# The negated row maxima of a windowed attention as 16 rows of 64 queries instead of 32 rows of 32

## The chip, the cores and the metric

One core of one Trainium2 chip. The metric is the device time of one execution of the kernel in microseconds, as the median of several runs. Five engines work side by side, each through its own queue in order: TensorE (PE, with its weight loads PEld), VectorE (DVE), ScalarE (ACT), GpSimd (POOL) and SyncE (SP), which issues the DMAs. They wait for one another through semaphores.

## The reference

Input x has 8 batches of 512 tokens with 128 features. It is normalised to xn (layer norm without weights), and then

```
s = windowed_attention(xn)          # 16 heads of 8 features, each query sees itself and the 63 keys before it
g = silu(mixture_of_experts(xn))    # 16 experts, top 4 in the 2 best of 4 groups, and one shared expert
out = x + s * g
```

In the attention, scores are q.k / sqrt(8), a softmax runs over the 64 keys of the window, and the weighted values go through Wo. A softmax is computed here with the usual shift: the row maximum of each query and head is subtracted ahead of the exponential.

## The kernel before, in words

Up to some 248 us the kernel normalises the tokens, runs the mixture of experts for all batches and writes q, k and v, split into bf16 parts, to DRAM (the first stage). Then the attention runs in 64 steps, one for each block of 64 queries of all 16 heads (8 batches of 8 blocks). TensorE's, VectorE's and ScalarE's code for the steps is written out for the first batch (8 steps), stands once as the body of a loop over the other seven batches, and ends with a tail. The order of each engine is the order in which `step` (TensorE L1282, VectorE L1018) calls its parts; nothing reorders it.

A step of block j makes two banks of scores, one for each half of the heads (`HALVES` = 2, 8 heads or positions a half). A bank has 128 partitions, the keys of a window of two blocks, and 512 columns, 8 heads by 64 queries. So keys lie on partitions, and the maximum over the keys of a query is a maximum across partitions. The parts around the change are these:

1. TensorE, `scores` (L1209): a mask matmul (L1218) and 8 matmuls of 64 columns (L1220) into each of the two banks. There are four such banks, so scores of block j wait for the exponentials of block j-2.
2. VectorE, `row_max` (L961), once for each bank: a reduction with a 32x32 transpose (L967). It takes each group of 32 columns, which is half the queries of one head, and reduces over the keys of each quarter of the partitions. The result `mx` has 128 partitions (4 quarters of keys by 32 queries) and 16 columns a bank, 32 in all: column 2n + h is half h of the queries of head n.
3. TensorE, `max_transpose` (L1224): a transpose of `mx` to 32 rows of 128 columns in the bank `ps_mx` (L1227).
4. VectorE, `minus_max` (L971): the maximum over the four quarters, negated, 32x32 (L974); `max_high` (L977): its copy as bf16 (L980); `max_low` (L982): what the copy lost, as a second bf16 part (L984). Both parts go to `nm`, the first at partition 0, the second at partition 32 (`LO_ROW`).
5. TensorE, `shift` (L1229): matmuls that add the negated maxima to the scores in the banks. The weights are a slice of the constant `head_row`, a matrix with ones in the row of one head and half (and in the row of its second part), which spreads this row of `nm` over all 128 keys. One matmul covers 32 columns, so there are 16 a bank (L1234).
6. ScalarE, `probabilities` (L675): an exponential for each bank (L680), as soon as that bank's shift is done, and a cast to f16 (L687). POOL makes the low part (L538), and TensorE multiplies with the values (`values`, L1238) three blocks later.

VectorE's order in one step is: two row maxima; `denominator` (L991) and `value_sum` (L995) of the block three before; `minus_max`; `normalise` (L1002) of that earlier block; `max_high`; then in turn the gate product (L1010) or the residual sum (L1015) of an earlier tile; `max_low`. TensorE's is: scores of this block, values of the block three before, shift of the block before, an output projection or back transpose, the transpose of an earlier output (L1258), and the transpose of this block's maxima. `minus_max` waits for that transpose (`mxt_ok`), `shift` for `max_low` (`nm_ok`).

The constant `head_row` is built by POOL in the first stage, in four pieces of one memset (L443) and two selects (L446) each, between the low parts of the experts' hidden values (`low_part`, L498). A few matmuls with `head_row` as weights keep TensorE running in the first and last steps (`idle_while`, L1277); their result isn't used.

Of the kernel before, what the change touches and what calls it, by code (L numbers as in the profile page):

```python
# [17 lines left out]
P = 128  # L18
BATCH, SEQ, D = 8, 512, 128
HEADS, HD, WINDOW = 16, 8, 64  # L20
# [16 lines left out]
BLK = WINDOW  # L37
BLOCKS = SEQ // BLK
HALVES = 2
HB = BLOCKS * HALVES  # L40
POS = HEADS // HALVES
HALF_ROWS = 2 * HEADS
# [15 lines left out]
LO_ROW = 32  # L58
SBANKS = 4
# [7 lines left out]
def build(nc, x, wq, wk, wv, wo, gate_k, gate_b, w_gate, w_up, w_down, sw_gate, sw_up, sw_down, out):  # L67
    f32, f32r = mybir.dt.float32, mybir.dt.float32r
    bf16, f16 = mybir.dt.bfloat16, mybir.dt.float16
# [6 lines left out]
    with ctx:  # L76
        def sb(name, shape, dt):
            return ctx.enter_context(nc.sbuf_tensor(name, shape, dt))

        def sem(name):  # L80
            return ctx.enter_context(nc.semaphore(name))

        def wait(eng, s, v):

            if isinstance(v, int) and v <= 0:
                return
            eng.wait_ge(s, v)
# [17 lines left out]
        ident = sb("ident", [P, P], f32)  # L105
# [4 lines left out]
        mask_t = sb("mask_t", [P, 2 * BLK], bf16)  # L110
        mask_first = sb("mask_first", [P, 2 * BLK], bf16)
        ident_q = sb("ident_q", [P, POS, BLK], bf16)
        head_row = sb("head_row", [P, HALF_ROWS, P], bf16)
        expert_row = sb("expert_row", [2 * CPART + EXPERTS, ROUTED, P], bf16)
        expert_at = sb("expert_at", [2 * CPART + EXPERTS, EXPERTS], bf16)
        tri_g = sb("tri_g", [P, GROUPS, GROUPS], f32)
# [45 lines left out]

        v_win = [sb(f"v_win{u}", [P, 2, UNIT_BLOCKS // 2, HEADS * VC], bf16) for u in range(2)]
        mx = [sb(f"mx{p}", [P, HALF_ROWS], f32) for p in range(2)]
        nm = [sb(f"nm{p}", [P, BLK // 2], bf16) for p in range(2)]

        prob = sil + hid[0:2]
        p_hi, p_lo = ([work[:, at + p * SEQ // 2:at + (p + 1) * SEQ // 2].bitcast(f16) for p in range(PBUFS)]
# [11 lines left out]

        ps_s, ps_pv, ps_o, ps_mx = bank[0:SBANKS], bank[4:6], bank[6], bank[7]
        o_rec = [ps[:, HEADS * VC:HEADS * VC + HEADS] for ps in ps_pv]
        nm_f = ps_mx[0:HALF_ROWS, 2 * P:2 * P + BLK // 2]


        x_in = [sem(f"x_in{b}") for b in range(BATCH)]
# [23 lines left out]
        score_ok, mx_ok, mxt_ok, nmf_ok, nmhi_ok, nm_ok, shift_ok = (sem(n) for n in  # L210
            ("score_ok", "mx_ok", "mxt_ok", "nmf_ok", "nmhi_ok", "nm_ok", "shift_ok"))
# [182 lines left out]
        def _(pool):  # L394
            steps = [0]

            def then(ins):

                steps[0] += 1
                ins.then_inc(pool_step, 1)  # L400
                pool.wait_ge(pool_step, steps[0])
# [7 lines left out]
                                         pattern=[[1, GROUPS], [-1, GROUPS]], channel_multiplier=0))  # L409
# [5 lines left out]
            for n in range(PARTS):  # L415
                rows = expert_at[n * CPART:n * CPART + EXPERTS, :]
                last = nc.gpsimd.affine_select(out=rows, in_=rows, compare_op=ALU.not_equal, fill=1.0, base=0,
                                               pattern=[[-1, EXPERTS]], channel_multiplier=1)
# [20 lines left out]
            PIECES = 4  # L439

            def rows_of_halves(n):
                cols = slice(n * HALF_ROWS // PIECES, (n + 1) * HALF_ROWS // PIECES)
                then(nc.gpsimd.memset(head_row[:, cols, :].rearrange("r h k -> r (h k)").bitcast(f32), 0.0))  # L443
                for lead in (0, LO_ROW):
                    rows = head_row[lead:lead + HALF_ROWS, cols, :]
                    then(nc.gpsimd.affine_select(out=rows, in_=rows, compare_op=ALU.not_equal, fill=1.0, base=-cols.start,  # L446
                                                 pattern=[[-1, HALF_ROWS // PIECES], [0, P]], channel_multiplier=1))

            def window_masks():
                then(nc.gpsimd.memset(mask_t[:, :], 0.0))  # L450
# [13 lines left out]
            def pass2_constants(c):  # L464

                b, f = divmod(c, CHUNKS)
                if b == 2 and f % 2 == 0 and f // 2 < PIECES:
                    rows_of_halves(f // 2)
                if b == 3 and f == 0:
                    window_masks()  # L470
                if b == 4 and f == 0:
                    then(nc.gpsimd.memset(k_stack[0].rearrange("r h t -> r (h t)").bitcast(f32), 0.0))
                if b == 4 and f in (4, 8):
                    pool.wait_ge(c3_ok, len(ROUTE_GROUPS))
                    nc.gpsimd.memset(q_stack[f // 8][:, :, :].rearrange("r h t -> r (h t)").bitcast(f32), 0.0).then_inc(zero_ok, 1)
# [235 lines left out]
        def _(dve):  # L711
# [259 lines left out]
            def minus_max(j):  # L971
                wait(dve, nm_ok, j)
                dve.wait_ge(mxt_ok, j + 1)
                nc.vector.tensor_reduce(nm_f[:, :], ps_mx[0:HALF_ROWS, 0:P].rearrange("h (c q) -> h q c", c=4),  # L974
                                        AX.X, ALU.max, negate=True).then_inc(nmf_ok, 1)

            def max_high(j, k):  # L977
                dve.wait_ge(nmf_ok, j + 1)
                wait(dve, shift_ok, HALVES * (j - 1))
                nc.vector.tensor_copy(nm[k % 2][0:HALF_ROWS, :], nm_f[:, :]).then_inc(nmhi_ok, 1)  # L980

            def max_low(j, k):  # L982
                dve.wait_ge(nmhi_ok, j + 1)
                nc.vector.tensor_tensor(nm[k % 2][LO_ROW:LO_ROW + HALF_ROWS, :], nm_f[:, :], nm[k % 2][0:HALF_ROWS, :],  # L984
                                        ALU.subtract).then_inc(nm_ok, 1)

            def denominator(j, p):
# [65 lines left out]
        def _(pe):  # L1053
            mm = nc.tensor.matmul
# [169 lines left out]
            def max_transpose(j, k):  # L1224
                pe.wait_ge(mx_ok, HALVES * (j + 1))
                wait(pe, nmf_ok, j)
                nc.tensor.transpose(ps_mx[0:HALF_ROWS, 0:P], mx[k % 2][:, :], ident[:, :]).then_inc(mxt_ok, 1)  # L1227

            def shift(j, k):  # L1229
                pe.wait_ge(nm_ok, j + 1)  # L1230
                for h in range(HALVES):
                    for row in range(2 * POS):
                        cols = slice(row * BLK // 2, (row + 1) * BLK // 2)
                        last = mm(ps_s[(k * HALVES + h) % SBANKS][:, cols], head_row[:, h * 2 * POS + row, :], nm[k % 2][:, :],  # L1234
                                  start=False, stop=True, skip_group_check=True)
                    last.then_inc(shift_ok, 1)

# [99 lines left out]
```

## Time and profile before

| what | value |
|---|---|
| three runs | 450.7, 449.38, 451.44 us; median 450.7 |
| profiled execution | 449.67 us, of which 448.0 lie between its first and last instruction (the span) |
| granted TensorE clock, mean | 0.970 of full speed |
| busy in the span | PE 416.5 us (93%), DVE 347.2 (78%), POOL 309.3 (69%), ACT 294.2 (66%) |
| shift matmuls (L1234) | 2048, 62.1 us busy, mean of one 177 ns |
| score matmuls of 64 columns (L1220) | mean of one 193 ns |
| row maxima (L967) | 128, 84.1 us busy |
| chain that ended last, by engine | PE 47%, DVE 33%, issue 12%, POOL 4% |

The span is the time from the first instruction to the last, so the profiled execution is 1.7 us longer than its span. Busy shares are means over stages with different limits: the first stage up to some 248 us and the attention behind it are to be read apart. TensorE's instructions overlap and their ends are modelled, so its busy time alone doesn't say that it is the limit. In the rows below, a bracket at the end of a line of the timeline is the time that the engine sat idle ahead of this instruction and what released it.

### The profile page before, as it was taken

Reading aid. Unit: us, or ns where it says so; the run is one execution under the profiler, and the core shown is the slowest. Engines: PE = TensorE matmul, PEld = TensorE weight load, DVE = VectorE, ACT = ScalarE, POOL = GpSimd, SP = SyncE. Lnnn points to the kernel's source line nnn. Section 1 sums busy time; section 2 is a strip of 40 time slices with the busy share of each in tenths; the row PEclk is TensorE's granted clock in tenths of the full one; section 3 lists DMA queues with packets and bytes.
Section 4 is the critical chain, followed back from the end, with each engine's and each line's share of the span. In section 5 each row is a group of like instructions: output and inputs, shape, how many; then the busy total and the mean of one; then the engine's idle time right before and its main releaser. Section 6 shows DMA issues by size and latency. Waiting matters only on the chain.

```text
span 448.0 us, 15687 instructions
## 1 busy us (share of the span) xinstructions
PE 416.5 (93%) x5567; PEld 330.6 (74%) x5567; DVE 347.2 (78%) x929; ACT 294.2 (66%) x622; POOL 309.3 (69%) x286
## 2 busy tenths in 40 slices
PE   6999899997894999999999989799999999999996
PEld 5987677775663777777777677588787878787873
DVE  6587766579897465656656689789999999999993
ACT  3442556543533666666575588688888888888883
POOL 3205978796943688757676678668787887878783
PEclk9679999999996999999999999989999999999999
DMA  8830212110001356556995266548483838383600
GB/s 197 208 74 0 72 52 79 47 45 0 0 1 51 99 151 184 163 159 195 214 272 164 45 120 113 106 104 151 93 156 86 161 79 166 78 172 76 122 12 26
DMA packets 57313, 48.09 MB, mean 107 GB/s; under 512 B 14400, under 2 KB 53696, under 8 KB 55744
## 3 DMA queue, kind: packets, MB, share of 16 engines
q1 hardware_dynamic: 57280, 47.68, 45.8%
q8 instruction: 18, 0.29, 0.3%
q14 instruction: 15, 0.12, 0.1%
HBM read 24.85 MB, written 22.81 MB: 106 GB/s over the span
## 4 chain that ended last, share of the span: by engine, by line
PE 47%; DVE 33%; issue 12%; POOL 4%; DVEq 2%; ACT 1%; DMA 1%; POOLq 0%; ACTq 0%
PE bank L1058 11%; PE bank L1060 11%; PE bank L1059 11%; DVE mx L967 10%; DVE o_sum L995 3%; PE bank L1077 2%; PE bank L1157 2%; PE bank L1234 2%; DVE o_norm L1002 2%; DVE nm L984 2%; DVE bank L991 2%; POOL h_lo L502 2%; PE bank L1218 2%; DVE bank L974 2%; DVE sil L923 1%
## 5 line engine op out<-in xcount | busy, mean ns | idle before, releaser
L502 POOL TENSOR_TENSOR h_lo<-hid,h_hi 128x512 fp32r<-128x512 f32 x72 | 93.8, 1307 | 70.8 <-ACT h_hi L651 48.0
L538 POOL TENSOR_TENSOR work<-sil,work 128x512 f16<-128x512 f32 x64 | 72.9, 1160 | 23.3 <-PE bank L1253 12.2
L538 POOL TENSOR_TENSOR work<-hid,work 128x512 f16<-128x512 f32 x64 | 72.8, 1159 | 21.7 <-PE bank L1253 17.5
L967 DVE TRANSPOSE_TENSOR_REDUCE mx<-bank 128x16 f32<-128x512 f32 x128 | 84.1, 695 | 4.7 <-PE bank L1220 1.8
L923 DVE TENSOR_TENSOR sil<-sil,bank 128x512 f32<-128x512 f32 x64 | 43.9, 685 | 44.2 <-PE bank L1060 34.3
L646 ACT ACTIVATE sil<-bank 128x512 f32<-128x512 f32 x72 | 43.0, 598 | 41.8 <-PE bank L1060 41.2
L1234 PE MATMUL bank<-nm,head_row 128*128 128x32 bf16 x2048 | 62.1, 177 | 4.2 <-issue 4.1
L1234 PEld LDWEIGHTS bank<-nm,head_row 128*128 128x128 bf16 x2048 | 55.9, 96 | 6.1 <-issue 4.3
L651 ACT CAST h_hi<-hid 128x512 fp32r<-128x512 f32 x72 | 44.2, 614 | 23.8 <-DVE hid L926 23.0
L926 DVE TENSOR_TENSOR hid<-sil,bank 128x512 f32<-128x512 f32 x64 | 44.0, 687 | 4.0 <-PE bank L1157 1.8
L1218 PE MATMUL bank<-ident_q,mask_t 128*128 128x512 bf16 x112 | 43.0, 384 | 0.6 <-ACT sil L680 0.4
L680 ACT ACTIVATE hid<-bank 128x512 f32<-128x512 f32 x64 | 34.7, 595 | 13.1 <-PE bank L1234 13.0
L680 ACT ACTIVATE sil<-bank 128x512 f32<-128x512 f32 x64 | 34.8, 595 | 12.4 <-PE bank L1234 12.3
L1058 PE MATMUL bank<-h_hi,dn_hi 128*128 128x512 f32 x72 | 36.2, 503 | 2.2 <-POOL h_lo L502 2.1
L1252 PE MATMUL bank<-v_win,work 128*128 128x50 bf16 x512 | 35.4, 185 | 1.8 <-POOL work L538 1.2
L687 ACT CAST work<-hid 128x512 f16<-128x512 f32 x64 | 36.5, 617 | 0.8
L687 ACT CAST work<-sil 128x512 f16<-128x512 f32 x64 | 36.4, 617 | 0.8
L1253 PE MATMUL bank<-v_win,work 128*128 128x50 bf16 x512 | 35.1, 184 | 0.0
L1252 PEld LDWEIGHTS bank<-v_win,work 128*128 128x128 f16 x512 | 29.7, 96 | 3.1 <-ACT work L697 2.3
L995 DVE TENSOR_REDUCE o_sum<-bank 128x128 f32<-128x384 f32 x64 | 31.7, 495 | 0.0
L1253 PEld LDWEIGHTS bank<-v_win,work 128*128 128x128 f16 x512 | 29.6, 96 | 0.0
L697 ACT COPY work<-bank 64x64 f32<-64x64 f32 x128 | 26.0, 203 | 4.2 <-PE bank L1258 3.5
(213 smaller groups left out, 1085.8 us busy)
## 6 DMA issues: line engine op xcount, KB each, us to landing
v_win<-v_scr SPq DMA_DIRECT2D x16, 400.0 KB, 3.2
q_stack<-q_scr SPq DMA_DIRECT2D x16, 384.0 KB, 7.4
k_stack<-k_scr SPq DMA_DIRECT2D x8, 480.0 KB, 5.7
shared<-k_scr SPq DMA_DIRECT2D x8, 480.0 KB, 5.7
v_scr<-v_tok SPq DMA_DIRECT2D x8, 400.0 KB, 2.5
q_scr<-qk_part SPq DMA_DIRECT2D x16, 192.0 KB, 2.4
x_all<-in_L_attn_x SPq DMA_DIRECT2D x8, 256.0 KB, 3.5
q_scr<-qk_part SPq DMA_DIRECT2D x16, 128.0 KB, 2.3
```

What stands on the lines that cost most here:

```text
L502: nc.gpsimd.tensor_tensor(h_lo[h][:, :], hid[h][:, :], h_hi[h][:, :].bitcast(f32), ALU.subtract).then_inc(hlo_ok, 1)
L538: nc.gpsimd.tensor_tensor(p_lo[k], prob[k][:, :], p_hi[k], ALU.subtract).then_inc(plo_ok, 1)
L680: nc.scalar.activation(prob[at][:, :], ps_s[at][:, :], ACT.Exp).then_inc(prob_ok, 1)
L687: nc.scalar.copy(p_hi[at], prob[at][:, :]).then_inc(phi_ok, 1)
L967: nc.vector.tensor_reduce(mx[k % 2][:, h * 2 * POS:(h + 1) * 2 * POS], ps_s[(k * HALVES + h) % SBANKS][:, :].rearrange("p (n q) -> p n q", ...
L1058: mm(dst, a_hi, b_hi, start=start, stop=False)
L1059: mm(dst, a_hi, b_lo, start=False, stop=False)
L1060: return mm(dst, a_lo, b_hi, start=False, stop=stop)
L1218: mm(dst[:, :], mask[:, :], ident_q[:, :, :].rearrange("r h q -> r (h q)"), start=True, stop=True)
L1234: last = mm(ps_s[(k * HALVES + h) % SBANKS][:, cols], head_row[:, h * 2 * POS + row, :], nm[k % 2][:, :], start=False, stop=True, skip_gro ...
L1252: mm(dst, p_hi[at][:, cols], v, start=True, stop=False)
L1253: last = mm(dst, p_lo[at][:, cols], v, start=False, stop=True)
```

## The change

`mx` is made as before. It is now transposed in two pieces, the even columns (the first 32 queries of each head) and the odd ones, each to 16 rows of 128 columns, side by side in the same bank. The negated maximum is so laid out as 16 rows, one a head, of 64 queries. The copy and the remainder follow this shape, and `shift` takes one matmul of 64 columns for each head, 8 a bank. `head_row` needs a matrix for each head only, 16 instead of 32, and is half as wide; its four pieces are half as large. Its ones lie in 16 rows at partition 0 and 16 at partition 32.

```diff
-        head_row = sb("head_row", [P, HALF_ROWS, P], bf16)
+        head_row = sb("head_row", [P, HEADS, P], bf16)
...
-        nm = [sb(f"nm{p}", [P, BLK // 2], bf16) for p in range(2)]
+        nm = [sb(f"nm{p}", [P, BLK], bf16) for p in range(2)]
...
-        nm_f = ps_mx[0:HALF_ROWS, 2 * P:2 * P + BLK // 2]
+        nm_f = ps_mx[0:HEADS, 2 * P:2 * P + BLK]
...
             def rows_of_halves(n):
-                cols = slice(n * HALF_ROWS // PIECES, (n + 1) * HALF_ROWS // PIECES)
+                cols = slice(n * HEADS // PIECES, (n + 1) * HEADS // PIECES)
...
-                    rows = head_row[lead:lead + HALF_ROWS, cols, :]
+                    rows = head_row[lead:lead + HEADS, cols, :]
...
-                                                 pattern=[[-1, HALF_ROWS // PIECES], [0, P]], channel_multiplier=1))
+                                                 pattern=[[-1, HEADS // PIECES], [0, P]], channel_multiplier=1))
...
-                nc.vector.tensor_reduce(nm_f[:, :], ps_mx[0:HALF_ROWS, 0:P].rearrange("h (c q) -> h q c", c=4),
+                nc.vector.tensor_reduce(nm_f.rearrange("n (h q) -> n h q", h=2), ps_mx[0:HEADS, 0:2 * P].rearrange("n (h c q) -> n h q c", h=2, c=4),
                                         AX.X, ALU.max, negate=True).then_inc(nmf_ok, 1)
...
-                nc.vector.tensor_copy(nm[k % 2][0:HALF_ROWS, :], nm_f[:, :]).then_inc(nmhi_ok, 1)
+                nc.vector.tensor_copy(nm[k % 2][0:HEADS, :], nm_f).then_inc(nmhi_ok, 1)
...
-                nc.vector.tensor_tensor(nm[k % 2][LO_ROW:LO_ROW + HALF_ROWS, :], nm_f[:, :], nm[k % 2][0:HALF_ROWS, :],
+                nc.vector.tensor_tensor(nm[k % 2][LO_ROW:LO_ROW + HEADS, :], nm_f, nm[k % 2][0:HEADS, :],
                                         ALU.subtract).then_inc(nm_ok, 1)
...
-                nc.tensor.transpose(ps_mx[0:HALF_ROWS, 0:P], mx[k % 2][:, :], ident[:, :]).then_inc(mxt_ok, 1)
+                both = mx[k % 2][:, :].rearrange("p (n h) -> p h n", h=2)
+                for h in range(2):
+                    last = nc.tensor.transpose(ps_mx[0:HEADS, h * P:(h + 1) * P], both[:, h, :], ident[:, :])
+                last.then_inc(mxt_ok, 1)
...
-                    for row in range(2 * POS):
-                        cols = slice(row * BLK // 2, (row + 1) * BLK // 2)
-                        last = mm(ps_s[(k * HALVES + h) % SBANKS][:, cols], head_row[:, h * 2 * POS + row, :], nm[k % 2][:, :],
+                    for row in range(POS):
+                        cols = slice(row * BLK, (row + 1) * BLK)
+                        last = mm(ps_s[(k * HALVES + h) % SBANKS][:, cols], head_row[:, h * POS + row, :], nm[k % 2][:, :],
                                   start=False, stop=True, skip_group_check=True)
                     last.then_inc(shift_ok, 1)
```

## Rows read from the trace of the kernel before

**Rows 1.** Stretches (us): length; busy per engine (instructions); granted clock; DMA share; GB/s.

```profile
93.00:141.00 48.00, 37.59 (x159) 26.17 (x157) 44.91 (x79) 20.23 (x36) 33.11 (x37) 0.96 0.00 1
...
296.00:436.00 140.00, 135.00 (x3368) 111.52 (x3365) 135.71 (x440) 122.45 (x293) 110.89 (x98) 1.00 0.58 113
```

**Rows 2.** Timeline of one step: start, us, engine, line, operation, out<-in, count.

```profile
360.16 0.28 PE L1227 MATMUL bank<-ident,mx 128*32 128x128 f32 x1
360.18 0.49 DVE L995 TENSOR_REDUCE o_sum<-bank 128x128 f32<-128x384 f32 x1
...
360.50 0.40 PE L1220 MATMUL bank<-q_stack,shared 128*128 128x64 bf16 x8
360.59 0.27 DVE L974 TENSOR_REDUCE bank<-bank 32x32 f32<-32x128 f32 x1
...
360.78 0.26 DVE L1002 TENSOR_TENSOR o_norm<-o_sum,bank 128x128 f32<-128x128 f32 x1
...
360.97 0.17 DVE L980 CAST nm<-bank 32x32 bf16<-32x32 f32 x1
361.08 0.29 DVE L1015 TENSOR_TENSOR work<-bank,x_all 128x128 f32<-128x128 f32 x1
...
361.40 0.18 DVE L984 TENSOR_TENSOR nm<-bank,nm 32x32 bf16<-32x32 f32 x1
...
361.61 1.31 DVE L967 TRANSPOSE_TENSOR_REDUCE mx<-bank 128x16 f32<-128x512 f32 x2
...
361.64 0.96 PE L1234 MATMUL bank<-nm,head_row 128*128 128x32 bf16 x32
```

**Rows 3.** Waits, 296 to 430 us: who waited for whom: us, times, longest.

```profile
PEld bank L1227 <- DVE mx L967: 11.2, 40, 0.4
```

**Rows 4.** VectorE's groups, 299 to 437 us: busy us, mean ns, idle before.

```profile
L995 DVE TENSOR_REDUCE o_sum<-bank 128x128 f32<-128x384 f32 x49 | 24.3, 496 | 0.0
L974 DVE TENSOR_REDUCE bank<-bank 32x32 f32<-32x128 f32 x48 | 13.1, 273 | 0.0
...
L984 DVE TENSOR_TENSOR nm<-bank,nm 32x32 bf16<-32x32 f32 x48 | 8.7, 180 | 1.5
```

**Rows 5.** Waits from 257 to 296 us.

```profile
DVE bank L974 <- PE bank L1227: 4.8, 4, 2.4
...
PE bank L1234 <- issue: 4.1, 3, 2.7
```

**Rows 6.** Timeline of TensorE in the first stage: four token transposes.

```profile
60.58 0.61 PE L1091 MATMUL bank<-ident,x_norm 128*128 128x128 f32 x4
```

**Rows 7.** VectorE's groups by shape, 100 to 146 us.

```profile
L806 DVE TENSOR_REDUCE q_stack<-q_stack 128x64 f32<-128x256 f32 x1 | 0.4, 419 | 0.0
...
L784 DVE TENSOR_TENSOR q_stack<-q_stack 128x64 f32<-128x64 f32 x1 | 0.2, 226 | 0.0
```

**Rows 8.** Timeline of the first attention steps: transpose of the maxima and reduction behind it.

```profile
249.96 0.28 PE L1227 MATMUL bank<-ident,mx 128*32 128x128 f32 x1 [0.17 <-DVE mx L967]
...
250.28 0.29 DVE L974 TENSOR_REDUCE bank<-bank 32x32 f32<-32x128 f32 x1 [0.38 <-PE bank L1227]
...
255.27 0.27 PE L1227 MATMUL bank<-ident,mx 128*32 128x128 f32 x1
...
255.65 0.29 DVE L974 TENSOR_REDUCE bank<-bank 32x32 f32<-32x128 f32 x1 [0.78 <-PE bank L1227]
```

**Rows 9.** POOL's groups, 84 to 146 us.

```profile
L446 POOL TENSOR_SCALAR_AFFINE_SELECT head_row<-head_row 32x1024 bf16<-32x1024 bf16 x8 | 8.7, 1084 | 1.2 <-POOL head_row L443 0.3
...
L459 POOL TENSOR_SCALAR_AFFINE_SELECT ident_q<-ident_q 128x512 bf16<-128x512 bf16 x1 | 0.7, 665 | 0.1
```

**Rows 10.** Timeline of POOL and VectorE beside the building of `head_row`.

```profile
101.87 2.31 POOL L446 TENSOR_SCALAR_AFFINE_SELECT head_row<-head_row 32x1024 bf16<-32x1024 bf16 x2
...
103.29 0.97 DVE L791 TENSOR_TENSOR q_stack<-q_stack 128x64 f32<-128x64 f32 x1
...
116.96 0.69 DVE L923 TENSOR_TENSOR sil<-sil,bank 128x512 f32<-128x512 f32 x1 [0.85 <-POOL h_lo L502]
```

## The prediction, written before the changed kernel ran

> **What bounds the kernel now.** I read the busy time by stage first, then one step in order of time, then the waits of the same stretch. In the stretch from 296 to 436 us VectorE is busy 135.7 of 140 us and TensorE 135.0 [rows 1], so the shares alone don't decide. The step does: the reader is to follow VectorE from its value sum at 360.18 to the next pair of row maxima at 361.61 and see that each instruction starts before the end of the one ahead of it or within 0.03 us behind it, without a wait [rows 2]. TensorE, in the same step, sits idle in front of the transpose of the maxima until VectorE's second row maximum is done; the waits add this up to 11.2 us in 40 steps, 0.28 us each [rows 3]. Nothing on VectorE waits in return. So in this stretch VectorE sets the pace, 48 reductions in the 138 us from 299 to 437, 2.88 us a step [rows 4], and TensorE has 0.28 us to spare.
>
> Two other stretches matter. In steps 0 to 2 of the attention stage VectorE has no value sums yet, and the path runs over TensorE's shift, the first exponential and the next scores. From 257 to 296 us VectorE does wait, four times and 4.8 us in all, for the transpose of the maxima [rows 5]; TensorE itself stood still 4.1 us in the shift, with nothing that the profile shows to release it [rows 5], in the first passes through its step code. I count 61 of the 64 steps (all but the first three) as paced by VectorE.
>
> **The change part by part.**
>
> *The shift.* 32 matmuls of 32 columns take 0.96 us, one of them 0.18 (its mean stands in the table): (0.96 - 0.18)/31 = 25 ns from start to start. Eight score matmuls of 64 columns take 0.40 us, one 0.19: 0.21/7 = 30 ns [rows 2]. 16 of these are 0.48 us against 0.81: 0.33 us less of TensorE a step. The Trainium skill, "TensorE: Matmul & The Clock Gate", section "Back-to-back issue gap", puts 1 to 64 columns at one price of about 25 ns; the 30 ns of the 64-column row is above it. By the page the saving would be 0.41 us, and the forecast would not change, as TensorE waits either way.
>
> *The transposes.* Two instead of one. Four token transposes of 128x128 take 0.61 us, one 0.28 [rows 2, 6]: 0.33/3 = 0.11 us each beyond the first. TensorE's balance is -0.33 + 0.11 = -0.22 us a step, which only makes its wait longer.
>
> *VectorE's three small instructions.* Their partitions fall from 32 to 16 and their columns double. Lanes run side by side (128x128 for the product takes 0.26 us and 32x128 for the reduction 0.27 [rows 2]), so the columns count.
> - The reduction reads 256 columns instead of 128. It takes 273 ns now; the value sum reads 384 in 496 [rows 4]. In between, 256 columns give 273 + (496 - 273)/2 = 384 ns, +0.11; a reduction of 256 columns from SBUF took 419 [rows 7], +0.15. I take +0.12, near the interpolation, which has the same source.
> - The copy to bf16 grows from 32 to 64 columns. The instruction behind it starts 0.11 us after it, while it still runs (360.97, 361.08 [rows 2]), so between 0 and +0.03; I take 0.015.
> - The subtraction grows likewise. From 180 ns at 32 columns [rows 4] to 260 at 128 [rows 2] is 0.8 ns a column, and 64 columns took 226 elsewhere [rows 7]: +0.03 to +0.045; I take 0.035. It and the row maximum behind it start only at the end of the instruction ahead (361.37 to 361.40, 361.58 to 361.61 [rows 2]), so this counts in full.
>
> Sum 0.17 us a step (0.14 to 0.225). The Trainium skill, "VectorE: DVE Perf Modes", section "The TRN2 errata", gives 120 cycles plus one a column at 0.96 GHz for a PSUM source: 258 ns for today's reduction against the 273 of the row, so it agrees nearly. By its slope the three would add 0.13 + 0.03 + 0.03 = 0.20 us, and the forecast would be 1.8 us higher.
>
> *The new wait.* The reduction waits for both transposes. Behind it in VectorE's queue stand the normalisation, the copy, the gate or residual, the subtraction and the next row maxima, so all of a stall counts. Today a transpose that starts at 360.16 is answered by a reduction at 360.59, 0.43 us later, and all of it is covered by the value sum that VectorE runs meanwhile [rows 2]. Without that cover the answer came 0.32 us (249.96 to 250.28) and 0.38 us (255.27 to 255.65) after its start [rows 8]. The slack is thus 0.05 to 0.11 us and the second transpose takes 0.11: a stall of 0 to 0.06. I take 0.03.
>
> Together 0.20 us a step (0.14 to 0.285); times 61 this is **+12.2 us** (8.5 to 17.4).
>
> *The rows of constants on POOL.* Built in four pieces, each of one memset and two selects of 1084 ns over 1024 columns; after, 512 columns. A select of 512 columns took 665 ns [rows 9]: 2 x 0.42 = 0.84 us a piece less, and the memset, whose price I don't count, halves besides. POOL's low parts are queued behind. The fourth piece ends just ahead of the low part for which VectorE then sits idle 0.85 us (at 116.96); and VectorE's 64-column instruction at 103.29 takes 0.97 us [rows 10] where the same shape took 0.23 [rows 7], and ends with the third piece's select (101.87 + 2.31 = 104.18 against 104.26 [rows 10]). VectorE is busy 44.9 of the 48 us from 93 to 141 against TensorE's 37.6 [rows 1], so it sets the pace there and both come through: -0.85 - 0.7 = **-1.5 us** (0 to -2.5, as other instructions there are slow beside POOL too).
>
> *First and last steps.* Half the shift releases the first exponential: 15 x 25 + 180 = 555 ns against 7 x 30 + 190 = 400, so 0.15 us earlier in the three first steps and once at the end: **-0.6 us** (0 to -1).
>
> *The code.* Each step issues 70 matmuls with 70 loads now, 55 with 55 after. If TensorE's unexplained pauses of 4.8 us are its instructions arriving late, a fifth less code saves about a fifth: **-1.0 us** (-2.4 to +2, as the breaks move).
>
> Sum: +12.2 - 1.5 - 0.6 - 1.0 = +9.1. The profiled execution took 449.67 us (span 448.0), which gives 458.8. The median of the three runs shown is 450.7, 1.0 above it, so I expect 459.8 as the median.
>
> **The rivals.**
> - *TensorE sets the pace* (not slower). The Trainium skill, "Perfetto Trace Analysis", section "Optimizing Tensor Performance", says larger matmuls are more efficient than smaller ones; taken as the rule for this kernel, the change is a gain. On rows: -0.22 x 61 = -13.4 and -1.5 - 0.6 - 1.0 give 449.7 + 1.0 - 16.5 = 434 us. For it: 135.0 busy of 140. Against it: TensorE's 0.28 us of waiting in each step [rows 3], and its busy time counts overlapping ends. It would decide only if VectorE's growth stayed below zero.
> - *The growth hides* (no change). If the three instructions are bound by a fixed cost of issue, their columns are free and only the stall of 0.03 and a little remain: 0.05 x 61 - 3.1 = 0, so 450.7. For it: starts 0.11 to 0.19 us apart while the records overlap. Against it: the value sum's own start to start (0.41 us for 384 columns) against the reduction's (0.19 for 128) [rows 2], which already grows by 0.86 ns a column.
> - *The second transpose is exposed in full* (slower still). If its result comes late by the whole 0.11 us, as where TensorE reaches the pair late behind the transpose of the outputs, the step grows by 0.28: 17.1 - 3.1 = 14, so 464.7. For it: a slack no larger than 0.11. Against it: in most steps TensorE stands ready ahead of time.
>
> That the edit doesn't halve the matmuls can't be: their number is written in the code.
>
> **How the numbers follow.** Forecast 0.74, TensorE 0.06, hidden growth 0.09, full exposure 0.11. What a measurement here can tell from no change is 0.5%, 2.3 us. Forecast and full exposure both lie above that: slower 0.85; hidden growth is the same: 0.09; TensorE is faster: 0.06. The forecast's own terms reach from 453 (all at their low ends: 8.5 - 2.5 - 1 - 2.4 = +2.6) to 467 (the stall at 0.06, so 0.23 x 61 = 14.0, no gain from constants and start, and +2 of code). That leaves out the cases at 434 and 450.7 (0.15) and holds the one at 464.7, so the range is 453 to 467.
>
> **What would show it.** Right: VectorE still without gaps from 296 to 436, the step at 3.08 us, the reduction near 0.39, the subtraction near 0.215, a gap ahead of the reduction of at most 0.06; TensorE's wait for the row maxima near 0.28 + 0.22 + 0.20 = 0.7 us a step; the shift's 16 matmuls in about 0.64 us; the selects near 0.67 and the gap at 117 gone. Wrong: row maxima that wait for scores (TensorE paces), a step of 2.9 us or less (growth hidden), a reduction that waits 0.1 us for the transposes in each step (exposure), or a start of the stage at 248 us that moves by several us.

## The result, and the profile after

The changed kernel took 454.35 us (median of six runs, 453.2 to 454.98), the kernel before 450.38 beside it (six runs, 447.92 to 452.08): a ratio of 1.009, 95% interval 1.0063 to 1.0117. It is slower by 4.0 us. The forecast was 459.8, 9.1 us slower than before; the direction came out, the size didn't: less than half of the forecast rise. The profiled execution took 454.77 us (span 453.1), 5.1 more than the one before, and the rest of this section goes by these two profiles.

First the page of the kernel after: TensorE's busy time fell from 416.5 to 402.9 us, and the shift went from 2048 matmuls and 62.1 us to 1024 and 40.8.

```profile
span 453.1 us, 13703 instructions
...
PE 402.9 (89%) x4543; PEld 314.9 (70%) x4607; DVE 356.5 (79%) x929; ACT 294.1 (65%) x622; POOL 304.6 (67%) x286
...
L1237 PE MATMUL bank<-nm,head_row 128*128 128x64 bf16 x1024 | 40.8, 193 | 1.7 <-DVE nm L984 0.7
```

The stretches of [rows 1], after (length; busy per engine; clock; DMA share; GB/s). In the second, TensorE lost 17 us of 135, and VectorE is busy 136.2 of 140 as before: the engine that paced has not changed, it only gets through fewer steps in the same time.

```profile
93.00:141.00 48.00, 39.72 (x173) 29.33 (x171) 43.22 (x80) 21.20 (x37) 30.59 (x37) 0.95 0.00 1
296.00:436.00 140.00, 118.31 (x2455) 93.63 (x2501) 136.20 (x413) 114.89 (x275) 103.31 (x92) 1.00 0.57 112
```

One step after, against [rows 2] (start, us, engine, line). Each VectorE instruction still starts before the one ahead of it ends, or within 0.03 us behind it. From the reduction's start to the next instruction it is 0.34 us, where it was 0.19; for the copy 0.13 (0.11), for the subtraction 0.24 (0.21). The reduction starts 0.42 us after the value sum, as before (0.41), and 0.43 after the first transpose, as before: two transposes are covered as one was.

```profile
360.32 0.39 PE L1229 MATMUL bank<-ident,mx 128*16 128x128 f32 x2 [0.45 <-DVE mx L967]
360.33 0.49 DVE L995 TENSOR_REDUCE o_sum<-bank 128x128 f32<-128x384 f32 x1
...
360.75 0.42 DVE L974 TENSOR_REDUCE bank<-bank 16x64 f32<-16x256 f32 x1
...
361.09 0.27 DVE L1002 TENSOR_TENSOR o_norm<-o_sum,bank 128x128 f32<-128x128 f32 x1
...
361.29 0.20 DVE L980 CAST nm<-bank 16x64 bf16<-16x64 f32 x1
...
361.42 0.27 DVE L1015 TENSOR_TENSOR work<-bank,x_all 128x128 f32<-128x128 f32 x1
...
361.72 0.21 DVE L984 TENSOR_TENSOR nm<-bank,nm 16x64 bf16<-16x64 f32 x1
...
361.96 1.31 DVE L967 TRANSPOSE_TENSOR_REDUCE mx<-bank 128x16 f32<-128x512 f32 x2
...
361.99 0.64 PE L1237 MATMUL bank<-nm,head_row 128*128 128x64 bf16 x16
```

VectorE's groups from 299 to 437 us (busy us, mean ns), against [rows 4], and TensorE's wait for the maxima from 296 to 430 us, against [rows 3]: 25.9 us in 43 steps, 0.60 a step, where it was 0.28.

```profile
L974 DVE TENSOR_REDUCE bank<-bank 16x64 f32<-16x256 f32 x45 | 18.9, 421 | 0.0
...
L984 DVE TENSOR_TENSOR nm<-bank,nm 16x64 bf16<-16x64 f32 x45 | 9.6, 214 | 1.4
L980 DVE CAST nm<-bank 16x64 bf16<-16x64 f32 x45 | 9.3, 206 | 0.0
```

```profile
PEld bank L1229 <- DVE mx L967: 25.9, 43, 0.7
```

Where the 5.1 us come from is read off the starts of the row maxima (L967), 64 steps numbered from 0, in the timelines of both kernels:

| stretch | before | after | difference |
|---|---|---|---|
| up to the first row maximum | 248.59 | 246.70 | -1.9 |
| steps 0 to 3 | 7.80 | 8.38 | +0.6 |
| steps 3 to 16 | 41.92 | 39.45 | -2.5 |
| steps 16 to 63 | 135.28 (2.878 a step) | 144.12 (3.066) | +8.8 |
| behind it | 14.41 | 14.45 | 0.0 |

The row of steps 3 to 16 stands out. Each of these steps does more on VectorE, as in the row below it, and yet they are quicker. Before, steps 6, 13 and 14 took 4.19, 5.28 and 3.88 us; after, none of these 13 steps took more than 3.2. The pauses of TensorE of [rows 5] (4.1 us in the shift, and VectorE's 4.8 of waiting behind them) have no counterpart after: the waits from 257 to 296 us have neither a row of VectorE waiting for the transposes nor one of the shift behind "issue".

### The profile page after: what moved, and what is told of

Read it like the earlier page. It is cut to its first block, busy times and chain, and to the rows that moved or that the text cites. A ratio compares the mean times of both kernels' runs of the same rounds, so it can differ in the third digit from the quotient of the medians.

```text
span 453.1 us, 13703 instructions
## 1 busy us (share of the span) xinstructions
PE 402.9 (89%) x4543; PEld 314.9 (70%) x4607; DVE 356.5 (79%) x929; ACT 294.1 (65%) x622; POOL 304.6 (67%) x286
## 4 chain that ended last, share of the span: by engine, by line
PE 39%; DVE 38%; issue 16%; POOL 3%; DVEq 2%; ACT 1%; DMA 1%; POOLq 0%; ACTq 0%
DVE mx L967 11%; PE bank L1058 11%; PE bank L1060 11%; PE bank L1059 11%; DVE o_sum L995 5%; PE bank L1077 2%; DVE o_norm L1002 2%; PE bank L1157 2%; DVE bank L991 2%; DVE nm L984 2%; DVE sil L923 2%; DVE hid L926 2%; DVE nm L980 1%; POOL h_lo L502 1%; DVE work L1010 1%
## 5 line engine op out<-in xcount | busy, mean ns | idle before, releaser
L967 DVE TRANSPOSE_TENSOR_REDUCE mx<-bank 128x16 f32<-128x512 f32 x128 | 84.1, 695 | 4.6 <-PE bank L1220 2.7
L1229 PE MATMUL bank<-ident,mx 128*16 128x128 f32 x128 | 25.2, 278 | 23.9 <-DVE mx L967 23.9
L1237 PE MATMUL bank<-nm,head_row 128*128 128x64 bf16 x1024 | 40.8, 193 | 1.7 <-DVE nm L984 0.7
L1237 PEld LDWEIGHTS bank<-nm,head_row 128*128 128x128 bf16 x1024 | 33.6, 98 | 7.3 <-DVE nm L984 2.5
L1255 PE MATMUL bank<-v_win,work 128*128 128x50 bf16 x512 | 34.9, 184 | 1.7 <-POOL work L538 1.5
L1256 PE MATMUL bank<-v_win,work 128*128 128x50 bf16 x512 | 34.6, 183 | 0.0
L1229 PEld LDWEIGHTS bank<-ident,mx 128*16 128x16 f32 x128 | 7.2, 99 | 38.8 <-DVE mx L967 38.8
```

The source lines that it names most:

```text
L967: nc.vector.tensor_reduce(mx[k % 2][:, h * 2 * POS:(h + 1) * 2 * POS], ps_s[(k * HALVES + h) % SBANKS][:, :].rearrange("p (n q) -> p n q", ...
L1255: mm(dst, p_hi[at][:, cols], v, start=True, stop=False)
L1256: last = mm(dst, p_lo[at][:, cols], v, start=False, stop=True)
```

## Experiments

Two questions are open: why the pauses went, and whether VectorE's columns, the second transpose and the constant cost what the prediction says. The theory for the first (A in the expectations) is the prediction's own term "the code", but larger: TensorE's instructions arrive late in the first pass through its code, and less code ends it. The rival is that the pauses come from something else that the change moved, such as the times of the loads or the start of the stage.

The trace of before has more on this than the prediction used. Here is its timeline (start, us, engine, line): the shift of one step stops after 8 of its 32 matmuls and goes on 2.68 us later, released by nothing; VectorE's reduction then waits 2.36 us.

```profile
286.16 0.35 PE L1234 MATMUL bank<-nm,head_row 128*128 128x32 bf16 x8
...
289.20 0.76 PE L1234 MATMUL bank<-nm,head_row 128*128 128x32 bf16 x24 [2.68 <-issue]
...
290.38 0.29 DVE L974 TENSOR_REDUCE bank<-bank 32x32 f32<-32x128 f32 x1 [2.36 <-PE bank L1227]
```

And the DMA view of before (queue: packets, MB, share of 16 engines; a packet counts where it starts, with its whole time), from 245 to 300 us, then from 286.0 to 286.2:

```profile
q8 instruction: 8, 0.13, 1.2%
```

```profile
q8 instruction: 1, 0.02, 58.3%
```

Eight packets of 16 KB (0.13 MB) come over an instruction queue, q8. One of them starts as TensorE is about to stop, takes 1.87 us (0.583 of 16 engines over 0.2 us, if it is one engine's), and TensorE goes on 1.3 us after its end. This isn't chance: in the five traces that have pauses of TensorE of more than 0.5 us behind "issue" in this stretch (before, and e1, e5, e6 and e7 below), each of the nine pauses ended 1.3 to 1.5 us after the end of such a packet. From 300 to 430 us, in the later passes of the loop, the view of before has no packet of this queue, and TensorE has no such pause. A second instruction queue, q14, has four packets of 8 KB from 245 to 300 us in every kernel here, whatever TensorE's code. After the change q8 has six packets from 245 to 300 us:

```profile
q8 instruction: 6, 0.10, 0.8%
```

The Trainium skill, "Runtime: NRT & Kernel Launch", section "Instruction fetch mechanics", says that an engine's sequencer fetches code in blocks of 16 KiB over a DMA queue of its own, at a cost that is mostly hidden. The packets of q8 here have that size; that the cost is hidden holds for five of the eight, but not for the three behind which the shift of before stood still (4.1 us in [rows 5]).

The long pause costs more than its own length. TensorE stood for 2.68 us and then ran without a gap, at first still at a granted clock of 1.00; from 291.1 us the granted clock was 0.50 (1.2 of 2.4 GHz) for 3.4 us (columns as in [rows 1]):

```profile
291.20:294.40 3.20, 3.20 (x63) 2.80 (x60) 2.24 (x6) 2.43 (x6) 2.28 (x2) 0.50 0.36 92
```

The two matmuls of the output projection took 0.77 us in this stretch, where they take 0.47 at the full clock, and VectorE waited another 0.92 us for the transpose of the maxima in step 14. The four traces with a pause of more than 2 us (before, e1, e5, e6) have such a fall behind it, of 3.4 to 6.8 us. The six others, the kernel after among them, keep the full clock from 150 us to the end of the steps.

**e1_shift_32: the change, with 32 shift matmuls of 32 columns again.** VectorE, the transposes and the constant stay as in the kernel after; only TensorE's code is about as long as before.

```diff
-                    for row in range(POS):
-                        cols = slice(row * BLK, (row + 1) * BLK)
-                        last = mm(..., head_row[:, h * POS + row, :], nm[k % 2][:, :],
+                    for row in range(2 * POS):
+                        cols = slice(row * BLK // 2, (row + 1) * BLK // 2)
+                        part = slice(row % 2 * BLK // 2, (row % 2 + 1) * BLK // 2)
+                        last = mm(..., head_row[:, h * POS + row // 2, :], nm[k % 2][:, part],
```

> The changed kernel, but with two shift matmuls of 32 columns for each head again (32 a step, as in the kernel before). Theory A (VectorE paces the steps, and TensorE's pauses between 257 and 296 us come from the amount of its code): the step stays at 3.07 us, TensorE's wait for the row maxima shrinks by 0.33 us a step, and the pauses come back, so VectorE waits 3 to 5 us between 257 and 296 us: 457 to 459 us. Rival B (the pauses hang on where the code lies, or on chance): none come back, 454 to 455 us. Rival C (TensorE paces): 0.33 us x 61 more, 474 us.

Measured: 458.74 us (six runs, 453.42 to 459.31), before beside it 450.16; ratio 1.0156 (1.0113 to 1.0199). Steps 3 to 16 took 44.95 us, 5.5 more than after; steps 16 to 63 took 144.11, the same as after. In its DMA view (245 to 300 us), its timeline and its waits (299 to 430 us):

```profile
q8 instruction: 8, 0.13, 1.1%
```

```profile
287.92 0.22 PE L1257 MATMUL bank<-v_win,work 128*128 128x50 bf16 x1 [4.20 <-issue]
```

```profile
PEld bank L1229 <- DVE mx L967: 10.4, 37, 0.4
```

Eight packets again, and again a pause, now of 4.2 us and among the matmuls of the values. The steady steps don't care: TensorE's wait only shrinks from 0.60 to 0.28 us a step. So the halving of the shift is worth nothing there, and is worth the pauses. Only the execution of 458.97 us has a trace. One of the six took 453.42 us, as the kernel after does, so the pause is probably not there in every execution.

**e2_half_shift: before, with every second shift matmul left out.** Half the code of the shift goes, VectorE and the constant stay. So that the exponentials stay in range without half of the shift, the scores are scaled by 0.05.

```diff
-                    for row in range(2 * POS):
+                    for row in range(0, 2 * POS, 2):
...
-                                         scale=HD ** -0.5 if n == 0 else 1.0).then_inc(part1_ok[n], 1)
+                                         scale=0.05 * HD ** -0.5 if n == 0 else 1.0).then_inc(part1_ok[n], 1)
...
```

> The kernel before, with 16 of the 32 shift matmuls of a step left out (half of the queries are not shifted, and the scores are scaled by 0.05 so that their exponentials stay finite). Nothing else of TensorE, and nothing of VectorE, is changed. Theory A: the step stays at 2.88 us from 296 us on, the pauses of 4.8 us go: 445 to 447 us. Rival B (position or chance): they stay, 449 to 451 us. Rival C (TensorE paces): 16 x 25 ns x 61 = 24 us less, 426 us.

Measured: 444.27 us (443.53 to 445.2), ratio 0.9871 (0.9846 to 0.9896). The queue's row and the wait (245 to 300, and 296 to 430 us):

```profile
q8 instruction: 6, 0.10, 0.8%
```

```profile
PEld bank L1227 <- DVE mx L967: 30.4, 47, 0.8
```

Steps 3 to 16 took 36.46 us instead of 41.92, steps 16 to 63 135.10 instead of 135.28. TensorE's saving by itself is thus worth 5.9 us (450.16 - 444.27), and nearly all of it lies in the first passes. The start of the stage isn't what makes or ends the pauses: the first row maximum came at 248.55 us here, without them, and at 248.59 in before, with them.

**e4_small_loads: before, with key and query loads of one head of 16 from the second batch on.** TensorE's code is that of before to the last instruction; only the loads that run beside it are small. The other 15 heads keep the keys and queries of the batch before.

```diff
-                sp.dma_start(k_stack[u][0:ROWS, :, :], drop(unit_of(k_scr, b, u))).then_inc(stack_in[u], 16)
-                sp.dma_start(q_stack[u][0:ROWS, :, :], drop(unit_of(q_scr, b, u))).then_inc(stack_in[u], 16)
+                n = HEADS if used is None else 1
+                sp.dma_start(k_stack[u][0:ROWS, 0:n, :], drop(unit_of(k_scr, b, u))[:, 0:n, :]).then_inc(stack_in[u], 16)
+                sp.dma_start(q_stack[u][0:ROWS, 0:n, :], drop(unit_of(q_scr, b, u))[:, 0:n, :]).then_inc(stack_in[u], 16)
```

> The kernel before, with the loads of keys and queries cut to one of 16 heads from the second batch on (the other heads keep the values of the batch before), so the DMA queues are nearly free from 257 us on; TensorE's and VectorE's code is the same. If TensorE's pauses are its code arriving late because the loads are in its way, they go: 445 to 447 us. If its code arrives late by itself, or the pauses hang on where the code lies: they stay, 449 to 451 us.

Measured: 445.13 us (444.8 to 446.79), ratio 0.9891 (0.9865 to 0.9916). Eight packets, as its code is that of before, and no pause: steps 3 to 16 took 37.14 us. The reason shows in when the packets come. The DMA view from 279 to 286 us, first of before, then of e4 (the last row: an issue, its KB, the us to landing):

```profile
q1 hardware_dynamic: 291, 1.28, 91.9%
...
k_stack<-k_scr SPq DMA_DIRECT2D x1, 480.0 KB, 5.6
```

```profile
q1 hardware_dynamic: 386, 0.43, 18.3%
q8 instruction: 1, 0.02, 0.9%
...
k_stack<-k_scr SPq DMA_DIRECT2D x1, 30.0 KB, 1.9
```

In before the 16 engines are 92% busy with loads and no instruction packet starts in these 7 us. The sixth packet since 245 starts at 286.0 there, and between 280 and 281 in e4; the fifth started at 278.7 and 276.3. So code that is late behind loads is what stops TensorE, and a change of either, of the amount of code or of the loads, ends the pauses: 444.3 and 445.1.

e4 also prices them. From step 3 to 16 it differs from before in steps 6, 11, 13 and 14 alone, by 1.00, 0.30, 2.46 and 1.02 us, together 4.8 us; the other steps agree within 0.01. e2 is another 1.0 us shorter than e4 up to step 16, in steps 2, 3, 4 and 6 (0.33, 0.08, 0.18 and 0.40 us). There TensorE runs without a pause in e4, and VectorE still waits for its transpose in steps 2, 4 and 6: in these few steps the time of the shift itself counts.

**e9_after_small_loads: the change, with the same small loads.** If the loads cost anything else, the kernel after should gain too; if they only hold up the code, it has nothing left to gain. The edit is that of e4.

> The changed kernel, with the loads of keys and queries cut to one of 16 heads from the second batch on, as was done to the kernel before. Theory A (the loads cost the kernel before only by holding up TensorE's code, and the smaller code isn't held up): no change beyond 1 us, 453.5 to 455 us, where the kernel before gained 5.0. If the loads also slow other things (a port, memory), 3 to 5 us less, 449.5 to 451.5 us.

Measured: 454.06 us (452.56 to 454.59), against 454.35 of the kernel after. The kernels before beside the two took 451.17 and 450.38, so small loads are worth 0.3 to 1.1 us after the change, where they are worth 5.0 before it. In the profiles the steps gain nothing: steps 3 to 63 took 183.55 us in e9 and 183.57 in the kernel after. Code comes later beside the full loads there too: the fourth packet since 245 starts at 277.3 to 277.5 us in the kernel after and at 274.9 to 275.1 in e9, whose stage started only 0.6 us earlier. But TensorE doesn't come to a stop. The number of packets from 245 to 300 us follows TensorE's code and nothing else: eight in the kernels with 32 shift matmuls a step (before, e1, e4, and e5 and e6 below), six in those with 16 (after, e2, e9, and e3 and e7 below).

**e5_vector_only: before, with VectorE's three instructions over twice the columns.** The reduction reads its 128 columns twice, the copy and the subtraction cover 64; one transpose and 32 shift matmuls remain.

```diff
-        nm_f = ps_mx[0:HALF_ROWS, 2 * P:2 * P + BLK // 2]
+        nm_f = ps_mx[0:HALF_ROWS, 2 * P:2 * P + BLK]
...
-                nc.vector.tensor_reduce(nm_f[:, :], ps_mx[0:HALF_ROWS, 0:P].rearrange("h (c q) -> h q c", c=4),
+                nc.vector.tensor_reduce(nm_f.rearrange("h (r q) -> h r q", r=2), ps_mx[0:HALF_ROWS, 0:P].rearrange("h (c q) -> h q c", c=4).unsqueeze(1).to_broadcast([HALF_ROWS, 2, BLK // 2, 4]),
...
```

> The kernel before, with VectorE's reduction, copy and subtraction over twice the columns (the same 128 columns are read twice, the second half of the result is not used); one transpose, 32 shift matmuls and the wide constant as before. Theory A: 0.19 us a step x 61 = 11.6 us more, and no gain in the first stage; with the pauses as they are 461 to 463 us. If the pauses shrink because TensorE runs its code more slowly, 457 to 459 us. Rival (the columns are free): 450 us.

Measured: 459.73 us (457.27 to 460.83), ratio 1.02 (1.0169 to 1.023). This lies between the two times expected, and the pauses did shrink a little (from 4.1 to 3.7 us of waiting in the shift). VectorE's groups from 299 to 437 us, and the wait behind nothing from 245 to 300 us:

```profile
L974 DVE TENSOR_REDUCE bank<-bank 32x64 f32<-32x256 f32 x45 | 18.2, 404 | 0.0
...
L984 DVE TENSOR_TENSOR nm<-bank,nm 32x64 bf16<-32x64 f32 x45 | 9.6, 214 | 1.4
```

```profile
PE bank L1234 <- issue: 3.7, 2, 3.0
```

The columns alone lengthen steps 16 to 63 to 142.95 us, 3.041 a step: +0.163 of the change's +0.188. The pauses stay in the main, as the code does. What is left for 16 rows and the second transpose is 0.025 us a step, of which 0.017 is the longer reduction (421 against 404 ns). The second transpose is hidden but for 0.01 us at most in these steps. What is not accounted for is the start: the first row maximum came at 250.28, 1.7 us later than before, with the same first stage.

**e3_pool_twice: the change, with each piece of `head_row` built twice.**

```diff
                     rows_of_halves(f // 2)
+                    rows_of_halves(f // 2)
```

> The changed kernel, with each of the four pieces of the constant built twice in a row (the second time the same values), so POOL's load in the first stage is again about that of the kernel before. If the halved constant is what made the first stage shorter, the attention starts some 1 to 2 us later than in the changed kernel (at 248 to 249 us instead of 246.7), and the time is 455 to 456.5 us. If the earlier start is chance of the execution, nothing changes: 454 to 454.8 us.

Measured: 456.78 us (456.58 to 457.93), ratio 1.0137 (1.0112 to 1.0163). It is 2.4 us above the kernel after, or 1.6 if each is taken against the kernel before beside it (455 to 456.5 us were expected). POOL's group from 84 to 146 us, in the kernel after and in e3 (busy us, mean ns):

```profile
L446 POOL TENSOR_SCALAR_AFFINE_SELECT head_row<-head_row 16x512 bf16<-16x512 bf16 x8 | 5.2, 654 | 1.2
```

```profile
L446 POOL TENSOR_SCALAR_AFFINE_SELECT head_row<-head_row 16x512 bf16<-16x512 bf16 x16 | 10.1, 633 | 2.3
```

The first row maximum came at 248.58, where before had 248.59 and after 246.70. The work on POOL was the reason for the earlier start. Over all kernels with the halved constant the start lies at 245.25 to 247.06, over those with the whole one at 248.55 to 250.28, so a single pair of profiles gives this term no better than to 1.5 us or so.

**e6_direct_before and e7_direct_after: VectorE relieved, without and with the change.** A softmax doesn't change if the same number is subtracted from all scores of a query, so the negated maximum needs no second part: the reduction writes bf16 straight into `nm`, and the copy and the subtraction go. The diff is shown on the kernel before; the same is done to the kernel after:

```diff
-                nc.vector.tensor_reduce(nm_f[:, :], ps_mx[0:HALF_ROWS, 0:P].rearrange("h (c q) -> h q c", c=4),
-                                        AX.X, ALU.max, negate=True).then_inc(nmf_ok, 1)
-
-            def max_high(j, k):
...
-            def max_low(j, k):
...
+                wait(dve, shift_ok, HALVES * (j - 1))
+                nc.vector.tensor_reduce(nm[k % 2][0:HALF_ROWS, :], ps_mx[0:HALF_ROWS, 0:P].rearrange("h (c q) -> h q c", c=4),
+                                        AX.X, ALU.max, negate=True).then_inc(nm_ok, 1)
...
```

> The kernel before, with the negated maximum written by the reduction straight to the bf16 operand of the shift; the copy, the subtraction and the second part are left out (a softmax doesn't change with the value subtracted, as long as it is one value for a query and head). VectorE's step loses 0.19 + 0.21 = 0.4 us and more where the row maxima needn't wait for the subtraction. If VectorE still paced, 2.45 us a step: 450.2 - 0.42 x 61 = 424 us. I expect TensorE to take over: 2.88 - 0.28 = 2.6 us of work a step, 450.2 - 0.28 x 61 = 433 us, with TensorE without idle time and row maxima that wait for scores.

> The changed kernel with the same: reduction straight to bf16, no copy, no subtraction. VectorE's step: 3.07 - 0.14 - 0.24 = 2.69 us or less, TensorE's work 2.38 us. If VectorE paces: 454.4 - 0.4 x 61 = 430 us. Against the kernel before with the same (433 us expected), theory A says that the change is worth something once VectorE has room: 1 to 6 us faster than that one. If the change costs VectorE as much there as it does here (0.15 us a step from the reduction), and VectorE paces both, it is 5 to 9 us slower than that one.

Measured: e6 442.57 us (441.36 to 443.03), ratio 0.9817 (0.9797 to 0.9836); e7 429.09 (428.34 to 429.98), ratio 0.951 (0.9491 to 0.953), both against 451.17 of before. e6 falls short of the 433 that was expected of it. Its waits, from 245 to 300 us and then from 299 to 415 us:

```profile
DVE nm L974 <- PE bank L1213: 9.3, 11, 3.4
...
PE bank L1220 <- issue: 3.8, 2, 3.1
...
DVE nm L974 <- PE bank L1213: 6.9, 20, 0.4
```

The pauses are there again (two, with eight packets, as the shift has its 32 matmuls), and in the later steps VectorE now waits for the transpose of the maxima in 20 of 43: TensorE has become late. In e7 the same view from 299 to 415 us, and VectorE's group:

```profile
PEld bank L1215 <- DVE mx L967: 4.3, 22, 0.3
...
DVE nm L974 <- PE bank L1215: 0.2, 1, 0.2
```

```profile
L974 DVE TENSOR_REDUCE nm<-bank 16x64 bf16<-16x256 f32 x44 | 18.0, 410 | 2.1 <-PE bank L1215 0.2
```

VectorE paces again, at 2.626 us a step against 2.710 in e6, although its reduction takes 410 ns against 277. Between the profiles (spans 439.4 and 428.3) the 11.1 us are 1.7 of an earlier start, 5.1 in steps 3 to 16, 4.0 in steps 16 to 63 and 0.3 elsewhere. So the change that costs 4.0 us on the kernel before gains 13.5 once the two small instructions are gone, where 1 to 6 was expected, and e7 is 4.9% below before. Of this gain, the 4.0 in steps 16 to 63 is what the change is worth in the steady step.

e7 also shows that six packets don't rule out a pause. From 245 to 300 us TensorE stood once in the shift, and that step, 14, took 4.33 us:

```profile
PE bank L1223 <- issue: 1.3, 1, 1.3
```

The pause ended 1.4 us after the end of a packet that started at 282.8 to 283.0 us. What counts is whether the code is there when TensorE reaches it. That e7 reaches it sooner because its steps are shorter (2.4 to 2.9 us from step 3 to 13, where the kernel after has 2.9 to 3.2) fits this, but wasn't tested by itself.

## Why the prediction came out as it did

Term by term, with e4 as the kernel before without its pauses, and e2 as the kernel before without its pauses and with half of the shift:

| term | predicted | measured | how |
|---|---|---|---|
| VectorE's growth and the new wait | +12.2 | +11.8 | steps 16 to 63: 144.12 - 135.28 = 8.84; steps 3 to 16: 39.45 - 36.46 (e2) = 2.99 |
| rows of constants | -1.5 | -1.9 | 246.70 - 248.59; e3 gives it back |
| first and last steps | -0.6 | +0.6 | steps 0 to 3: 8.38 - 7.81 (e4) = 0.57; the end 0.04 |
| the code | -1.0 | -4.8 | steps 3 to 16: 37.14 (e4) - 41.92 = -4.78; nothing in steps 0 to 3 |
| the shorter shift in steps 3 to 6 | none | -0.7 | steps 3 to 16: 36.46 (e2) - 37.14 (e4) = -0.68 |
| sum | +9.1 | +5.1 | |

**The step that failed is "the code".** The mechanism was the right one: TensorE's instructions arrive late, and fewer instructions help. The size was taken in proportion, a fifth of the code for a fifth of 4.8 us, so -1.0; the runs show -4.8. A pause doesn't shrink in proportion: in the kernel after, with six packets instead of eight, all of it went; e1 brought it back with eight; e4 took it away with eight packets that came in time. The low end of this term, -2.4, was half of what happened, and the time lies in the range only because its low end lets every term be low at once; that is luck. [Rows 5] had the size: VectorE waited 4.8 us there, and 4.8 is what e4 gave back. The most that a term on an unexplained pause can give back is the whole pause with what follows it.

**"First and last steps" had the wrong sign.** I took TensorE's shift to be on the path of steps 0 to 2, and left VectorE's growth out of them. The shift is on the path in step 2, where e2 takes 0.33 us less than e4, and next to nothing (0.02) in steps 0 and 1. Otherwise VectorE itself runs without a gap there except for the transposes, as in [rows 8]: its chain from row maximum to row maximum sets the step, and it grew by 0.31 us in each of the three. Of this 0.20 is VectorE's columns (steps 0 to 3 took 7.46 us in e2 and 8.06 in e5) and 0.11 the second transpose (8.38 in the kernel after): with no value sum to cover them, both transposes are exposed (timeline of the kernel after):

```profile
248.07 0.40 PE L1229 MATMUL bank<-ident,mx 128*16 128x128 f32 x2 [0.18 <-DVE mx L967]
...
248.50 0.42 DVE L974 TENSOR_REDUCE bank<-bank 16x64 f32<-16x256 f32 x1 [0.49 <-PE bank L1229]
```

The reduction comes 0.43 us after the first transpose, where the two rows of before have 0.32 and 0.38.

**VectorE's pace held, by two errors that cancel.** The step grew by 0.188 us, predicted 0.20. The subtraction took 214 ns (0.034 us more, predicted 0.035) and the copy starts its successor 0.02 later (0.015). But the reduction took 421 ns: of its two neighbours, the 419 of [rows 7] was right and the interpolation of 384 was low by 0.04. And the new wait of 0.03 isn't there (e5: 0.01 at most). The Trainium skill, "VectorE: DVE Perf Modes", section "The TRN2 errata", gives by its slope an estimate of 0.20 us a step for the three instructions; the trace has 0.188 for the whole step. Its formula puts 256 columns at 392 ns as an estimate, below the 421 measured.

**TensorE's saving was priced rightly and is idle in the steady step.** 16 matmuls took 0.64 us, as said, and two transposes 0.39; the wait for the row maxima rose to 0.60 us a step (predicted 0.7). From (0.64 - 0.19)/15 a matmul of 64 columns follows the one ahead after 30 ns, as the score matmuls of [rows 2].

**The constants came out near, but not where I had put them.** The selects took 654 ns (predicted 665), and VectorE's busy time from 93 to 141 us fell by 1.69. The gap at 117 us is gone; one of 1.25 us opened at 120.53 instead. Part of the gain is in VectorE's slow instructions beside POOL, such as the 64-column one of [rows 10], from 0.97 to 0.22, while others became slow in their turn; which of them make up the 1.9 us isn't shown.

Of the rivals, "TensorE sets the pace" fell on the kernel as tuned, and e7 shows its condition: once VectorE's two small instructions are gone, the change gains in the steady step too (4.0 us in steps 16 to 63 between e6 and e7). Without that it gains only in the first passes (e2). The Trainium skill, "Perfetto Trace Analysis", section "Optimizing Tensor Performance", has the rule that larger matmuls are more efficient; these runs agree where TensorE is what a step waits for, and not in the steady step of the kernel as tuned. "The growth hides" fell in the step of 3.066 us. "The second transpose is exposed in full" fell in e5 for the steady steps, and holds in steps 0 to 2 alone.

## What to carry to other kernels

A pause of an engine that the profile puts down to "issue" in the first pass through written-out code is worth a look at the instruction queue in the DMA view: it can go as a whole with some of that engine's instructions, or with the loads beside it, so bound it by its whole length and by the stretch at half the clock that may follow it. An engine's work that lies idle in the steady step is worth nothing there, and may be worth a lot in the passes in which its code is still on the way. And before two parts of a correction are carried through a pipeline, ask whether the correction must be exact: dropping the second part gained 8.6 us on this kernel (e6), where rearranging both parts cost 4.0.

## What was not expected of the hardware

Key and query loads of 480 KB hold up a 16 KB packet of instructions: with them the sixth packet started 5 to 6 us later (286.0 against 280 to 281, of which 2.4 us had come up by the fifth) and took 1.87 us, where it took 1.05 in e4 (32.8% of 16 engines over the 0.2 us from 280.5). TensorE stood for up to 4.2 us on such a packet (e1); it had stopped at 283.7 us, and the packet started only after 285.1. Whether it is the queue's turn or the shared engines that delay the packet wasn't tried.

A reduction of 256 columns over 16 partitions took 421 ns and over 32 partitions 404 (e5), though the latter read 128 columns twice; which of the two, the partitions or the addresses, makes the 17 ns is open.
